# One program for a rope attention, the turning of ternary weights and a ternary network, with three of four attention batches between the network's products

### Which function is being tuned?

```python
# _L1_attn_a_ref, on layernorm(x); h = 16 heads, hd = 8
q = (x @ Wq + bq).reshape(b, l, h, hd)
k = (x @ Wk + bk).reshape(b, l, h, hd)
v = (x @ Wv + bv).reshape(b, l, h, hd)
q = _rope_apply(q, cos, sin)     # pairs: r*c - i*s, r*s + i*c
k = _rope_apply(k, cos, sin)
score = jnp.einsum('blhd,bmhd->bhlm', q, k) / math.sqrt(hd)
ctx = jnp.einsum('bhlm,bmhd->blhd', score, v).reshape(b, l, d)
return ctx @ Wo + bo

# _L1_ffn_ref, on layernorm(x); 128 -> 512 -> 512 -> 512 -> 128
h = jax.nn.silu(_tlin(x, w1_w, w1_s)) * _tlin(x, w2_w, w2_s)   # _tlin: einsum('bsi,oi->bso', x, w) * s
h = jax.nn.gelu(_tlin(h, h1_w, h1_s), approximate=False)
h = jax.nn.gelu(_tlin(h, h2_w, h2_s), approximate=False)
return _tlin(h, w3_w, w3_s)
```

### Which lines change?

The three programs become one, `rope_and_ternary`. Batch 0 of the attention runs first, with the turning of the weights (now in 11 groups of four blocks, one copy each) around its last steps; then come the network's chunks. The chunks 0, 2 and 4 of the network carry batches 1, 2 and 3 of the attention, whose products, turns, copies and additions stand between the network's own; their outputs are made at the head of chunks 1, 3 and 5. The attention now has two PSUM banks, one of them shared with the network's turned chunk, where it had all eight. The normalised input is made by ScalarE instead of VectorE, the loops are written out, and the loads have semaphores of their own.

The diff, cut to its core (removed lines are mostly left out; the functions of the network are otherwise as before):

```diff
-def transpose_blocks(nc, res, tag, jobs, arrived):
...
-def rope_attention(nc, res, tag, ins, load_next):
+def rope_and_ternary(nc, res, tag, ins, w):
...
+        ps5, ps7 = banks[5], banks[7]
...
+        def rope_batch(k):
+            return k // 2 + 1 if k % 2 == 0 and k // 2 + 1 < NB else None
+        def finished_batch(k):
+            return (k + 1) // 2 if k % 2 and (k + 1) // 2 < NB else None
+        def next_batch(k):
+            return (k + 3) // 2 if k % 2 and (k + 3) // 2 < NB else None
+        GROUPS = [("w1_w", w.w1T[:, :], [nat["w1_w"][:, o, :] for o in range(HT)]),
+                  ("w2_w", w.w2T[:, :], [nat["w2_w"][:, o, :] for o in range(HT)])]
+        for name, wT in (("h1_w", w.h1T), ("h2_w", w.h2T)):
+            for i in range(HT):
+                GROUPS.append((name, wT[:, i, :], [nat[name][:, o, i * P:(i + 1) * P] for o in range(HT)]))
+        GROUPS.append(("w3_w", w.w3T[:, :, :].rearrange("p o n -> p (o n)"), [nat["w3_w"][:, o * P:(o + 1) * P] for o in range(HT)]))
+        BEFORE = 4
...
+        def r_turn(pe, q):
+            pe.wait_ge(r_h_ready, q + 1)
+            if q % 2:
+                pe.wait_ge(raw_ready, q * TPC - 2)
+            elif q:
+                pe.wait_ge(hT_ready, q - 2 + 2)
+            for j in range(TPC):
+                last = nc.tensor.transpose(ps5[:, j * P:(j + 1) * P], rh[:, q % 2, j, :], ident[:, :])
+            last.then_inc(r_turned, 1)
+        def r_copy_hT(act, q):
+            act.wait_ge(r_turned, q + 1)
+            if q >= 2:
+                act.wait_ge(p_ready, (q - 1) * TPC)
+            nc.scalar.copy(rhT[:, q % 2, :], ps5[:, :]).then_inc(r_hT_ready, 1)
+        def p_bank(q, j):
+            return (ps7, ps5, ps7, ps7, ps7, ps5, ps7, ps5)[q % 2 * TPC + j]
+        def r_product(pe, q, j):
+            pe.wait_ge(r_hT_ready, q + 1)
+            n = q % 2 * TPC + j
+            if n == 0 and q:
+                pe.wait_ge(rx_ready, 2 * (q // 2))
+            if n >= 2:
+                pe.wait_ge(raw_ready, q // 2 * 2 * TPC + {2: 1, 3: 3, 4: 4, 5: 4, 6: 5, 7: 6}[n])
+            if n == 5 and q >= 2:
+                pe.wait_ge(hT_ready, q - 3 + 3)
+            nc.tensor.matmul(p_bank(q, j)[:, 0:3 * P], rhT[:, q % 2, j * P:(j + 1) * P], wqkv[:, :], start=True, stop=True).then_inc(p_ready, 1)
+        def r_raw(dve, q, j):
+            dve.wait_ge(p_ready, q * TPC + j + 1)
+            if j == 0 and q >= 2:
+                dve.wait_ge(used, q - 1)
+                dve.wait_ge(bys_ready, q - 1)
+            nc.vector.tensor_tensor(raw[:, q % 2, j, :], p_bank(q, j)[:, 0:3 * P], bqkv[:, :], ALU.add).then_inc(raw_ready, 1)
...
+        def r_by_sin(pool, q):
+            pool.wait_ge(raw_ready, (q + 1) * TPC)
+            if q >= 2:
+                pool.wait_ge(rot_ready, q - 1)
+            c = q % 2
+            for half in range(2):
+                s = slice(half * P, (half + 1) * P)
+                for first in range(2):
+                    last = nc.gpsimd.tensor_tensor(pairs(bys[:, c, :, s], first), pairs(raw[:, c, :, s], 1 - first),
+                                                   pairs(sin[:, tiles(c), :], first), ALU.mult)
+            last.then_inc(bys_ready, 1)
+        def r_rotate(dve, q):
+            dve.wait_ge(byc_ready, q + 1)
+            dve.wait_ge(bys_ready, q + 1)
+            nc.vector.tensor_tensor(byc[:, q % 2, :, :], byc[:, q % 2, :, :], bys[:, q % 2, :, :], ALU.add).then_inc(rot_ready, 1)
+        def r_values(pe, q):
+            c = q % 2
+            pe.wait_ge(rot_ready, q + 1)
+            pe.wait_ge(raw_ready, (q // 2 + 1) * 2 * TPC)
+            for j in range(TPC):
+                nc.tensor.matmul(ps7[:, 0:P], raw[:, c, j, 2 * P:3 * P], byc[:, c, j, P:2 * P],
+                                 start=(c == 0 and j == 0), stop=(c == 1 and j == TPC - 1))
+            if c:
+                pe.wait_ge(qT_ready, q)
+            for j in range(TPC):
+                last = nc.tensor.transpose(ps5[:, j * P:(j + 1) * P], byc[:, c, j, 0:P], ident[:, :])
+            last.then_inc(used, 1)
...
+        def r_take_vk(dve, r):
+            dve.wait_ge(used, 2 * r + 2)
+            if r:
+                dve.wait_ge(g_product, r)
+            nc.vector.tensor_tensor(vk[:, :], ps7[:, 0:P], diag[:, :], ALU.mult).then_inc(vk_ready, 1)
+        def r_join(pe, r):
+            pe.wait_ge(vk_ready, r + 1)
+            pe.wait_ge(qT_ready, 2 * r + 2)
+            nc.tensor.matmul(ps5[:, 0:P], vk[:, :], wo[:, :], start=True, stop=True).then_inc(g_product, 1)
+        def r_copy_G(act, r):
+            act.wait_ge(g_product, r + 1)
+            if r:
+                act.wait_ge(r_ready, r)
+            nc.scalar.copy(G[:, :], ps5[:, 0:P]).then_inc(g_ready, 1)
+        def r_outputs(pe, r):
+            pe.wait_ge(g_ready, r + 1)
+            for c, bank in enumerate((ps7, ps5)):
+                for j in range(TPC):
+                    last = nc.tensor.matmul(bank[:, j * P:(j + 1) * P], qT[:, c, j * P:(j + 1) * P], G[:, :], start=True, stop=True)
+            last.then_inc(r_ready, 1)
+        def r_add(dve, r):
+            dve.wait_ge(r_ready, r + 1)
+            dve.wait_ge(r_h_ready, 2 * r + 2)
+            for c, bank in enumerate((ps7, ps5)):
+                xk = X[:, tiles(2 * r + c), :]
+                nc.vector.tensor_tensor(xk, xk, bank[:, :].rearrange("p (j n) -> p j n", j=TPC), ALU.add).then_inc(rx_ready, 1)
+            dve.wait_ge(rx_ready, 2 * r + 2)
+            xb = X[:, r * TPB:(r + 1) * TPB, :]
+            nc.vector.tensor_tensor(xb, xb, bo[:, :].unsqueeze(1).to_broadcast([P, TPB, P]), ALU.add).then_inc(x_done, 1)
...
+                r_statistics(dve, 0)
+                r_statistics(dve, 1)
+                r_shift(dve, 0)
+                r_shift(dve, 1)
+                dve.wait_ge(bqkv_in, 16 * 3)
+                for j in range(TPC):
+                    r_raw(dve, 0, j)
+                dve.wait_ge(loaded, LOADS)
+                r_by_cos(dve, 0)
+                for j in range(TPC):
+                    r_raw(dve, 1, j)
+                r_rotate(dve, 0)
+                r_by_cos(dve, 1)
+                r_rotate(dve, 1)
+                r_statistics(dve, 2)
+                r_take_vk(dve, 0)
+                r_statistics(dve, 3)
+                r_add(dve, 0)
+                r_shift(dve, 2)
+                r_shift(dve, 3)
+                norm_chunk(0)
+                dve.wait_ge(scales_in, 16 * 5)
+                for mt in range(HT):
+                    gated(0, mt, mt)
+                for k in range(NCH):
+                    more, r = k + 1 < NCH, rope_batch(k)
+                    def next_gated(mts):
+                        for mt in mts:
+                            gated(k + 1, mt, HT + k * 3 * HT + place(0, mt, more))
+                    if finished_batch(k) is not None:
+                        r_add(dve, finished_batch(k))
                     if more:
...
+                        dve.wait_ge(turned, k + 1)
+                        norm_chunk(k + 1)
+                    if next_batch(k) is not None:
+                        r_statistics(dve, 2 * next_batch(k))
+                        r_statistics(dve, 2 * next_batch(k) + 1)
+                    if r is not None:
+                        for j in range(TPC):
+                            r_raw(dve, 2 * r, j)
+                        r_by_cos(dve, 2 * r)
+                        r_raw(dve, 2 * r + 1, 0)
+                        r_raw(dve, 2 * r + 1, 1)
+                        next_gated([0])
+                        r_raw(dve, 2 * r + 1, 2)
+                        next_gated([1])
+                        r_raw(dve, 2 * r + 1, 3)
+                        r_rotate(dve, 2 * r)
+                        r_by_cos(dve, 2 * r + 1)
+                        r_rotate(dve, 2 * r + 1)
+                        r_take_vk(dve, r)
+                        next_gated([2, 3])
+                    elif more:
+                        next_gated([0, 1])
+                        if next_batch(k) is not None:
+                            r_shift(dve, 2 * next_batch(k))
+                            r_shift(dve, 2 * next_batch(k) + 1)
+                        next_gated([2, 3])
...
+                    nc.vector.tensor_tensor(xk, xk, scaled[:, :, :], ALU.add).then_inc(x_ready, 1)
             @block.gpsimd
...
+                    if rope_batch(k) is not None:
+                        r_by_sin(pool, 2 * rope_batch(k))
+                        r_by_sin(pool, 2 * rope_batch(k) + 1)
+                    if next_batch(k) is not None:
+                        r_root(pool, 2 * next_batch(k))
+                        r_root(pool, 2 * next_batch(k) + 1)
...
+                r_normed(act, 0)
+                r_copy_hT(act, 0)
+                r_normed(act, 1)
+                r_copy_hT(act, 1)
+                r_copy_qT(act, 0)
+                r_copy_qT(act, 1)
+                copy_weights(range(BEFORE))
+                r_copy_G(act, 0)
```

(233 more changed lines are left out.)

182 lines of the change are left out of this document (76 added, 106 removed).

### What does the profiler show before the change?

One profiled execution on the slowest core, in us unless ns is written; L12 is line 12 of the kernel. 1 busy time (PEld: TensorE's weight loads), 2 busy tenths in 40 slices (PEclk: granted clock), 3 DMA queues, 4 the chain that ended last, 5 costly groups with the idle time before them and its releaser, 6 DMA issues. The chain is left out here.

```text
span 2807.0 us, 37599 instructions
## 1 busy us (share of the span) xinstructions
PE 2463.7 (88%) x14088; PEld 1233.5 (44%) x14196; DVE 1360.9 (48%) x2943; ACT 1186.3 (42%) x2196; POOL 424.3 (15%) x406
## 2 busy tenths in 40 slices
PE   4885698999999999995646899987999999979998
PEld 2654543443443443433524445543444444335554
DVE  4884265555555555523256211127877778511110
ACT  2224363444444444453400333336566666733332
POOL 3556340000000000002533000026000000000000
PEclk8995798999999999997667999998999999989999
DMA  1003273121121121003130000014111111000001
GB/s 41 1 0 122 80 229 115 52 79 58 54 81 57 56 81 57 24 24 119 44 102 0 0 0 0 0 19 146 37 56 48 49 40 49 8 10 0 0 0 30
DMA packets 125970, 138.00 MB, mean 49 GB/s; under 512 B 32165, under 2 KB 83138, under 8 KB 125048
## 3 DMA queue, kind: packets, MB, share of 16 engines
q1 hardware_dynamic: 120824, 131.18, 15.3%
q0 software_dynamic: 4992, 4.74, 0.6%
HBM read 94.26 MB, written 40.99 MB: 48 GB/s over the span
## 5 line engine op out<-in xcount | busy, mean ns | idle before, releaser
L1593 DVE TENSOR_REDUCE sma_table<-bank 128x4 f32<-128x512 f32 x576 | 377.6, 688 | 361.2 <-PE bank L1575 274.3
L1668 ACT ACTIVATE sma_probs<-bank 128x512 f32<-128x512 f32 x576 | 324.1, 597 | 478.0 <-PE bank L1654 329.2
L1593 DVE TENSOR_REDUCE smb_table<-bank 128x4 f32<-128x512 f32 x576 | 367.8, 687 | 110.4 <-PE bank L1575 83.4
L1668 ACT ACTIVATE smb_probs<-bank 128x512 f32<-128x512 f32 x576 | 316.0, 599 | 174.9 <-PE bank L1654 109.6
L1684 PE MATMUL bank<-sma_probs,sma_vs 128*64 128x512 f32 (+3 forms) x1536 | 319.8, 509 | 4.3
L208 ACT ACTIVATE ffn_act<-bank,g_sh 128x512 f32<-128x512 f32 x128 | 88.0, 687 | 387.6 <-PE bank L263 387.6
L162 DVE SCALAR_TENSOR_TENSOR ffn_act<-bank,g_s,ffn_gate 128x512 f32<-128x512 f32 x64 | 48.0, 751 | 402.0 <-ACT ffn_gate L200 383.3
L1575 PE MATMUL bank<-smb_ks,smb_qs 84*128 84x512 bf16 (+2 forms) x896 | 229.0, 307 | 15.7 <-DVE smb_table L1593 8.8
L1651 PE MATMUL bank<-sma_qs,sma_ks 74*128 74x512 bf16 (+3 forms) x768 | 233.0, 333 | 9.5 <-DMA sma_qs<-sma_m 5.4
L1651 PE MATMUL bank<-smb_qs,smb_ks 86*128 86x512 bf16 (+3 forms) x768 | 230.5, 330 | 8.3 <-DMA smb_qs<-smb_m 3.7
L1575 PE MATMUL bank<-sma_ks,sma_qs 72*128 72x512 bf16 (+2 forms) x896 | 227.5, 305 | 3.8 <-DVE sma_table L1593 3.6
(11 more groups left out here) (271 smaller groups left out, 3518.3 us busy)
## 6 DMA issues: line engine op xcount, KB each, us to landing
sma_work<-sma_r SPq DMA_DIRECT2D x64, 256.0 KB
sma_vs<-sma_v SPq DMA_DIRECT2D x12, 1024.0 KB, 10.4
sma_qs<-sma_q SPq DMA_DIRECT2D x64, 144.0 KB
sma_ks<-sma_k SPq DMA_DIRECT2D x64, 144.0 KB
smb_qs<-smb_q SPq DMA_DIRECT2D x64, 144.0 KB
smb_ks<-smb_k SPq DMA_DIRECT2D x64, 144.0 KB
sma_v<-sma_probs SPq DMA_DIRECT2D x3, 2048.0 KB, 9.8
sma_v<-sma_work SPq DMA_DIRECT2D x3, 2048.0 KB, 11.7
```

The lines of the kernel that those rows point to most:

```text
L1593: nc.vector.tensor_reduce(out, src, AX.X, ALU.max).then_inc(m_taken, 1)
L1668: nc.scalar.activation(probs[:, g % NPB, n * 512:(n + 1) * 512], psS[(first_unit(g) + n) % NS][:, :], ACT.Exp).then_inc(p_ready, 1)
```

### How fast was the old version?

| | before |
|---|---|
| median of 3 runs, us | 2810.59 (2809.94 to 2810.6) |
| the profiled execution, us | 2808.73 |
| its span in the profile, us | 2807.0 |
| mean granted clock of TensorE | 0.931 |
| busy: TensorE / VectorE / ScalarE / GpSimd | 88% / 48% / 42% / 15% |

### What was predicted before the run?

The prediction took the front to be bound by TensorE's waits for VectorE and GpSimd, the network by TensorE. Its sum was 2810.6 - 100 (shorter front) + 35 (passes) + 8 (waits) = 2754 us, range 2740 to 2772.

### What happened to the run time?

The edit saved 2.4% of the run time.

| | before | after |
|---|---|---|
| median, us | 2810.27 (2809.62 to 2810.6, 4 runs) | 2742.69 (2736.11 to 2744.99, 4 runs) |
| the profiled execution, us | 2808.73 | 2744.99 |
| its span, us | 2807.0 | 2743.3 |
| mean granted clock | 0.931 | 0.941 |

The ratio is 0.9762 (95% interval 0.9747 to 0.9777): 67 us faster.

A forecast was written before the change was run, and what follows sets the result against it.

The forecast's parts named there:

- What bounds the two stages: Attention with weight turning: TensorE waits for VectorE and GpSimd, busy 61.6 of 103 us; network: TensorE-bound, 293.7 of 294 us.
- The front becomes 100 us shorter: Ahead of the network, only batch 0 and the turning stay; the network's first product comes at 1464, 100 us earlier.
- The three pieces: Batch 0's chain: second products by sine end about 1443; values to outputs about 11 us; additions and normalisation 8 us.
- TensorE's passes cost 35 us for three batches: In the network, batches 1 to 3 take TensorE's time: 5.3 plus 6.4 us a batch, 35 us for three.
- Waits cost 8 us: In the network, TensorE, in order, still waits for turned chunks and copies: 8 us added in all.
- The way to a slower kernel: In the network, GpSimd and VectorE chains hold TensorE 30 us or more and halve its clock: some 2830 us, chance 0.03.

### Why was the prediction right, with one term too large?

The main cause of the measured 67 us: the three batches of the attention cost 82 us where they stood alone, and cost 33 to 36 us between the network's products. The first figure is from the kernel before with those batches left out (2725.74 against 2808.18 us), the second from the changed kernel with them left out (2706.68 against 2742.69 us, and 312.7 against 346.2 us for the network in the traces). That is some 48 us. Part of it is waits that are gone, and part is TensorE's own passes at a higher clock: the 16 output passes of batch 2 lasted 3.62 us in front, at a granted clock of 0.50, and 1.95 us in the network at 1.00 (those of the last batch took 2.05 us in front, at 1.00). How much each part is worth no run separates. The other 19 us are in front of the network: with one batch of attention left in each kernel, the changed one was 19.1 us ahead.

- **What bounds the two stages** was read rightly. In front, TensorE was busy 61.6 of 103 us at a granted clock of 0.70, while the network kept it busy 293.7 of 294 us at 0.99. With one program, but all four batches again in front of the network, the kernel took 2801.38 us, 7 us less than before (ratio 0.9975): that front was 132.7 us long with TensorE busy in 73.5. So one program alone, with the batches in this order, gives nearly nothing.
- **The front becomes 100 us shorter:** 100.6 us were measured (141.2 to 40.6). Within it the pieces shifted. The second chunk's products by sine were to end 20 us after the first statistics and ended after 22.9: the first chunk's could only begin when its additions were done, at 13.1 us and not at the 11.1 of the last load, and the second's lasted 5.04 us, not 4.17. From there to the additions it took 9.4 us where 11 were put; the additions and the normalisation took 8.3 where 8 were put. The three pieces as predicted add up to 39 us, while the prediction put the network's first product after 41: that the total fits to 0.3 us is in part luck.
- **TensorE's passes cost 35 us for three batches:** the chunks that carry a batch were 9.5 us longer and those behind them 1.8 us longer, 33.8 us for three, with 0.9 us of waits in them. Making every projection of these batches twice, 48 passes of 384 columns more, added 15.4 us, 0.32 us a pass, as in the trace, where four of them take 1.29 us; the estimate was 0.33. A pass of 128 columns was put at 0.13 us and took 0.11 (16 outputs in 1.79 us, from their start to that of the next product). A batch now costs what its passes last.
- **Waits cost 8 us:** this is the term that was mis-sized. The profile shows 0.9 us of new waits on TensorE in the network, 0.3 us a batch. The prediction counted copies and turned chunks for which TensorE, in order, would have to stand still; but between most steps and their use lie four passes of 512 columns of the network (behind an addition of the bias), eight to sixteen (behind a copy) or 32 (behind the chain through GpSimd and VectorE), 0.43 us each, and they cover the answer of the other engines. Only between the third and the fourth projection of a batch none lie, and there the 0.3 us stand. Of the 11 us between 2754 and 2743 us this term is 7 and the passes are 2; the rest is within the spread of the executions (2736 to 2745 us).
- **The way to a slower kernel**, a chain through GpSimd and VectorE that holds TensorE and lowers its clock, did not come about: the clock in the network stayed at 0.99. With GpSimd's products by sine made twice in the six chunks concerned, the rotated chunk was ready 3.2 us later and the kernel took 2741.79 us, no more than without. In the trace of the changed kernel a batch's second rotated chunk is ready at 1506.7 us and first used at 1514.5.

Why one arrangement of one program gains 7 us and the other 19: in the kernel before, the batches overlapped one another in front, 82.4 / 3 = 27.5 us each. Placed strictly one behind the other in the one program, they took 30.7 us each, and (30.7 - 27.5) x 3 = 10 us is most of the 12 between the two; that the lost overlap is the reason is worked out from these figures, and no run tests it alone. Of the 19 us the traces put some 10 behind the additions to x (15.6 us from there to the first product with two ends of programs and the turning of the weights between, 5.7 with the turning done earlier) and some 10 ahead of them (45.2 against 34.8 us, where both chunks are normalised at once and ScalarE does part of it). Of the latter, 4.6 us lie ahead of the first projection: TensorE waited 6.2 us there for the last of all loads, which it no longer does with semaphores for each group of loads. No run took these rewrites apart one by one, so their shares stay open.

### What carries over to other kernels?

Interleave a stage that is a chain of waits on several engines with one that fills a single engine, where their data are independent: the first then costs only its own work on the full engine (here 82 us became 33 to 36), and waits need to be added only where the slot between a step and its use is shorter than the chain that has to answer. Joining programs without interleaving them is worth what falls away at their borders, less what overlap the new order loses: here 19 us with one batch of attention and 7 us with four. The Trainium skill's page "Perfetto Trace Analysis" (section "Optimization Strategy") says that a kernel whose most contended engine changes over time may gain from interleaving those stages, and the runs agree: 2742.69 us with it and 2801.38 us without, in one program both times.

### What did the runs show of the hardware that was not expected?

GpSimd and VectorE slow each other. Four products by sine took 3.23 us while VectorE stood still, 4.19 us beside two products by cosine, and 5.04 us beside the rotation and two products by cosine. VectorE's instructions suffer as well: in the kernel before, the four that normalise a chunk took 2.50 us beside GpSimd and 1.11 us alone. The timeline of VectorE there:

```profile
1522.46 2.50 DVE L88 TENSOR_SCALAR rope_h<-g_x,rope_ln_mv,rope_ln_rstd 128x128 f32 x4
...
1561.36 1.11 DVE L88 TENSOR_SCALAR ffn_h<-g_x,ffn_ln_mv,ffn_ln_rstd 128x128 f32<-128x128 f32 x4 [1.12 <-POOL ffn_ln_rstd L67]
```

The products by cosine, each of 128 x 512 values, took 0.69 us where they began just ahead of GpSimd's first product and 1.33 us at most behind its start. An addition of that size with both inputs in SBUF took 0.69 us each of the eight times in the network, with GpSimd idle. The Trainium skill's page "SBUF — State Buffer" (section "Who interferes with whom") says that a VectorE instruction with two SBUF inputs contends with a GpSimd instruction that reads SBUF, and that tensor_scalar can contend too when it runs in a mode that uses both ports; the traces here agree with both, by the 1.33 against 0.69 us and by the 2.50 against 1.11 us, though they do not show the mode. Where GpSimd's products by sine were made twice, the second set ran while VectorE stood still and took the 3.23 us, so the doubled work lasted less than twice as long.
